# Expert logits from the unnormalised rows with centred gate weights, the softmax division in two steps, new round orders, and block tables made in PSUM

### What is the reference?

```python
# x: 16 batches of 128 rows of 128; ctx: 16 of 77 rows of 128
x = x + tanh(g_x) * xattn(layernorm(x), ctx)     # two attentions, each over the other's rows
                                                 # (77 rows interpolated to 128), mixed by a sigmoid gate
def ffn(x):                                      # on layernorm(x)
    xt = x.reshape(-1, 128)                      # 2048 tokens
    logits = xt @ gate_w.T + gate_b              # 8 experts
    top_v, top_i = top_k(logits, 2)
    act = (xt @ w0.T + b0) * silu(xt @ w1.T + b1)    # of the two chosen experts, 256 wide
    out = act @ w2.T + b2
    return (softmax(top_v) * out).sum(over the two)
x = x + tanh(g_f) * ffn(layernorm(x))
```

### What does the change do?

The transposes for the logits (D4) take `x_res` instead of the normalised rows, and the logit product uses gate weights from which the mean over the 128 features was taken (a product with a matrix of -1/128 and one addition); each logit is multiplied by the row's reciprocal deviation as VectorE reads it out of PSUM. The softmax division is one broadcast product for P1 and one for P2 in place of two each, and stands in the round of its reciprocal. The loops of all engines have another order: the positions, ranks and choice weights of a group come in one round with its logits, ScalarE copies x3T ahead of the probabilities, and the table of the Silu function is loaded after the loop. The products of the tables gain terms, so that PSUM holds the expert and the block's first row, and VectorE makes two operations of them; the early table moves to other columns of its bank. Twelve idle products ahead of the blocks are left out.

```diff
@@ -380,7 +381,8 @@
 
         @block.gpsimd
         def _(pool):
-            pool.memset(halfn[:, :], -0.5).then_inc(s_setup, 1)
+            pool.memset(halfn[:, :], -0.5)
+            pool.memset(mean_w[:, :], -1.0 / D).then_inc(s_setup, 1)
             pool.memset(one16[:, :], 1.0).then_inc(s_one, 1)
             pool.memset(ones[:, :], 1.0).then_inc(s_setup, 1)
             pool.memset(P1[:, :, :, S:128], 0.0).then_inc(s_setup, 1)
...
@@ -424,12 +426,12 @@
                     for k in range(2):
                         scatter_row(j, k)(g)
 
-            for i in range(13):
-                once(Lpw, i == 0, 0)
-                once(Lpw, i == 2, 2)
-                step(SC, i - 5)
-                step(Dpw, i - 3)
-                once(Lpw, i == 0, 1)
+            Lpw(0)
+            Lpw(1)
+            Lpw(2)
+            for i in range(NG + 2):
+                step(SC, i - 2)
+                step(Dpw, i)
 
             for j in range(NBLK):
                 if j >= NS:
...
@@ -546,21 +548,20 @@
                 act.wait_ge(s_gap, g + 1)
                 act.activation(lean[:, g, :, :], gap[:, g, :, :], ACT.Tanh, scale=0.5).then_inc(s_lean, 1)
 
-            for i in range(NG + 3):
-                step(B7, i - 3)
-                step(B2, i - 2)
-                once(act.preload_act_table, i == NG + 1, ACT.Silu)
-                step(A4, 2 * i - 2)
-                step(Wth, i - 5)
-                step(C2s, i - 3)
-                step(A2, i - 1)
-                step(C2t, i - 3)
+            for i in range(NG + 2):
                 step(A4, 2 * i - 1)
-                step(D5, i - 4)
-                step(B5, i - 2)
+                step(Lap, i)
+                step(Wth, i - 4)
                 once(copy_gate, i == 2)
+                step(B7, i - 2)
+                step(B2, i - 1)
+                step(A4, 2 * i)
+                step(C2s, i - 2)
+                step(D5, i - 3)
                 step(Dcp, i - 4)
-                step(Lap, i)
+                step(A2, i)
+                step(C2t, i - 2)
+                step(B5, i - 1)
 
 
             def F2(j):
...
@@ -575,14 +576,16 @@
 
 
             last = NG - 1
+            act.preload_act_table(ACT.Silu)
             Wth(last - 1)
+            D5(last)
+            Dcp(last - 1)
             F2(0)
-            D5(last)
+            Wth(last)
+            F2(1)
             Dcp(last)
-            F2(1)
             F5(0)
             F2(2)
-            Wth(last)
             for k in range(0, NBLK):
                 stage(F5, k + 1)
                 stage(F2, k + 3)
...
@@ -644,11 +647,11 @@
             def B3b(g):
                 p = g % 2
                 after("inverse")
-                for j in range(G):
-                    dve.tensor_scalar(P1[:, p, j, 0:S], P1[:, p, j, 0:S], rcp[:, g, j:j + 1], None, ALU.mult)
-                for j in range(G):
-                    ins = dve.tensor_scalar(P2[:, p, j, :], P2[:, p, j, :], rcp[0:S, g, G + j:G + j + 1], None, ALU.mult)
-                ins.then_inc(s_prob, 1)
+                dve.tensor_tensor(P1[:, p, :, 0:S], P1[:, p, :, 0:S],
+                                  rcp[:, g, 0:G].rearrange("p (j a) -> p j a", a=1).to_broadcast([128, G, S]), ALU.mult)
+                dve.tensor_tensor(P2[:, p, :, :], P2[:, p, :, :],
+                                  rcp[0:S, g, G:2 * G].rearrange("p (j a) -> p j a", a=1).to_broadcast([S, G, L]),
+                                  ALU.mult).then_inc(s_prob, 1)
 
             def C3a(g):
                 p = g % 2
...
@@ -703,12 +706,13 @@
             def batch_spread(v):
                 return v.rearrange("p (q a) -> p q a", a=1).to_broadcast([128, G, E])
 
-            def expert_row(v):
-                return v.rearrange("p (a e) -> p a e", a=1).to_broadcast([128, G, E])
-
             def Rlog(g):
                 dve.wait_ge(s_lg, g + 1)
-                did("logits", dve.tensor_tensor(lg[:, :, :], lg_ps, expert_row(gate_bB), ALU.add), s_lgr)
+                dve.wait_ge(s_rstd2, g + 1)
+                for j in range(G):
+                    ins = dve.scalar_tensor_tensor(lg[:, j, :], lg_ps[:, j, :], rstd[:, 1, G * g + j:G * g + j + 1], gate_bB,
+                                                   ALU.mult, ALU.add)
+                did("logits", ins, s_lgr)
 
             def other(v):
                 return v[:, :, 1::-1]
...
@@ -790,6 +794,10 @@
                     ins = dve.tensor_scalar(Wqk[:, n, :], W[w], shift[:, 2, n:n + 1], -SCALE, ALU.add, ALU.mult)
                 ins.then_inc(s_cen, 1)
 
+            def centre_gate():
+                dve.wait_ge(s_gmean, 1)
+                dve.tensor_tensor(gate_c[:, :], gate_wT, bank[7][:, 320:320 + E], ALU.add).then_inc(s_gatec, 1)
+
             def set_destinations():
                 dve.wait_ge(s_cst, 16)
                 did("counts", dve.tensor_copy(hot[:, 0, G, :], cst[:, C_BASE:C_BASE + E]))
...
@@ -800,64 +808,60 @@
 
             def early_counts():
                 dve.wait_ge(s_ecnt, 1)
-                link(dve.tensor_scalar(full_i[:, :], bank[0][0:E, 0:1], 1.0 / L, -0.498, ALU.mult, ALU.add))
+                link(dve.tensor_scalar(full_i[:, :], bank[0][0:E, 128:129], 1.0 / L, -0.498, ALU.mult, ALU.add))
                 dve.tensor_scalar(full[:, :], full_i[:, :], cst[0:E, C_LIST:C_LIST + 1], None, ALU.subtract).then_inc(s_etabv, 1)
 
             def early_experts():
 
                 dve.wait_ge(s_etab, 1)
                 dve.wait_ge(s_etabv, 1)
-                dve.tensor_scalar(taken[:, 0:1], bank[0][0:E, 1:2], float(K), None, ALU.min)
-                link(dve.tensor_tensor(taken[:, 1:2], bank[0][0:E, 1:2], full[:, :], ALU.subtract))
+                dve.tensor_scalar(taken[:, 0:1], bank[0][0:E, 129:130], float(K), None, ALU.min)
+                link(dve.tensor_tensor(taken[:, 1:2], bank[0][0:E, 129:130], full[:, :], ALU.subtract))
                 dve.scalar_tensor_tensor(taken[:, 2:3], taken[:, 1:2], float(K), taken[:, 0:1], ALU.min, ALU.subtract)
                 dve.tensor_scalar(cmp_e[:, :], cst[0:E, C_JS:C_JS + K], taken[:, 0:1], None, ALU.is_ge).then_inc(s_etabv, 1)
 
             def early_rows():
                 dve.wait_ge(s_etab, 2)
-                link(dve.tensor_copy(es_e[:, :, :].rearrange("p a j -> p (a j)"), bank[0][0:1, 16:16 + 2 * K]))
-                dve.tensor_scalar(e_i[:, 0:K], es_e[:, 0, :], E - 1.0, None, ALU.min)
-                link(dve.tensor_scalar(off_e[:, :], es_e[:, 0, :], float(LIST), None, ALU.mult))
-                link(dve.scalar_tensor_tensor(off_e[:, :], es_e[:, 1, :], float(L), off_e[:, :], ALU.mult, ALU.add))
-                link(dve.scalar_tensor_tensor(r_i[:, 0:K], cst[0:1, C_JS:C_JS + K], float(L), off_e[:, :], ALU.mult, ALU.add))
-                dve.sem_inc(s_etable, 1)
-
-            for i in range(NG + 3):
-                once(LSt, i == 0, 0)
-                if i == 0:
-                    centre_weights()
+                dve.tensor_scalar(e_i[:, 0:K], bank[0][0:1, 144:144 + K], E - 1.0, None, ALU.min)
+                dve.tensor_scalar(r_i[:, 0:K], bank[0][0:1, 144 + K:144 + 2 * K], float(L), None, ALU.mult).then_inc(s_etable, 1)
+
+            LSt(0)
+            centre_weights()
+            Lnb(0)
+            LSt(1)
+            for i in range(1, NG + 3):
+                once(early_experts, i == EARLY_G + 4)
+                step(C3a, i - 3)
+                step(Rlog, i - 4)
+                once(early_rows, i == EARLY_G + 4)
+                step(Rmax, i - 4)
+                step(C3b, i - 3)
+                step(Ridx, i - 4)
+                once(LSt, i == 2, 2)
+                step(Wgap, i - 4)
+                step(C3c, i - 3)
+                step(Roh, i - 4)
+                step(B1, i - 1)
+                step(Rboth, i - 4)
+                step(Dap, i - 4)
+                step(C5, i - 3)
+                step(Rcount, i - 4)
+                once(Lnb, i == 1, 1)
+                once(Lnb, i == 2, 2)
                 if i == 1:
+                    centre_gate()
                     set_destinations()
-                step(B3b, i - 2)
-                once(Lnb, i == 0, 0)
-                step(Rpos, i - 5)
-                once(early_counts, i == EARLY_G + 4)
-                step(Dap, i - 4)
-                step(C3a, i - 3)
-                once(LSt, i == 2, 2)
-                step(C3b, i - 3)
-                step(C3c, i - 3)
-                once(early_experts, i == EARLY_G + 4)
-                once(LSt, i == 0, 1)
-                step(B1, i - 1)
-                step(Rlog, i - 4)
-                step(Rmax, i - 4)
-                step(Ridx, i - 4)
-                step(C5, i - 3)
-                once(early_rows, i == EARLY_G + 4)
-                step(Wgap, i - 4)
-                step(Roh, i - 4)
+                step(Rlate, i - 4)
                 step(Dst, i - 3)
-                once(Lnb, i == 3, 2)
-                step(Rboth, i - 4)
-                step(Rcount, i - 4)
```

(98 more changed lines are left out.)

### What does the profiler show before the change?

One profiled execution on the slowest core, in us unless ns is written; L12 is line 12 of the kernel. 1 busy time (PEld: TensorE's weight loads), 2 busy tenths in 40 slices (PEclk: granted clock), 3 DMA queues, 4 the chain that ended last, 5 costly groups with the idle time before them and its releaser, 6 DMA issues.

```text
span 159.4 us, 3774 instructions
## 1 busy us (share of the span) xinstructions
PE 131.0 (82%) x1040; PEld 119.4 (75%) x1040; DVE 105.4 (66%) x510; ACT 89.6 (56%) x290; POOL 81.8 (51%) x95
## 2 busy tenths in 40 slices
PE   7978999989899885898268999999999999994000
PEld 7967989968688683765147999999999999993000
DVE  0544846898899996657707388677667666766561
ACT  3357698987697857223022467666767676761000
POOL 6230210116876774716870765665776667667400
PEclk9999999999999999557655599999999999999655
DMA  5999910001111101107970489799999978916487
GB/s 155 272 288 247 324 47 4 0 0 34 34 55 36 51 34 36 50 22 221 317 184 18 122 238 279 217 292 299 309 283 263 315 212 210 343 56 232 143 276 222
DMA packets 23066, 26.87 MB, mean 169 GB/s; under 512 B 3142, under 2 KB 15638, under 8 KB 22790
## 3 DMA queue, kind: packets, MB, share of 16 engines
q1 hardware_dynamic: 20342, 21.66, 46.9%
q0 software_dynamic: 2272, 4.72, 8.4%
q10 hardware_dynamic: 432, 0.25, 0.8%
HBM read 19.84 MB, written 6.78 MB: 167 GB/s over the span
## 4 chain that ended last, share of the span: by engine, by line
PE 43%; issue 15%; POOL 14%; DVE 10%; DMA 9%; ACT 4%; SPq 2%; DVEq 0%; POOLq 0%
PE bank L1184 11%; POOL y_rows L438 11%; PE bank L967 5%; PE bank L1195 4%; DMA xb<-xs_lists 4%; DMA y_rows<-yb,xb 3%; PE bank L1044 3%; POOL xs_lists L411 3%; PE bank L1046 2%; PE bank L1090 2%; DMA yin<-y_rows 2%; PE bank L1034 2%; PE bank L1022 2%; PE bank L1019 2%; DVE x_res L959 2%
## 5 line engine op out<-in xcount | busy, mean ns | idle before, releaser
L438 POOL DMA_INDIRECT y_rows<-yb,xb x39 | 37.3, 958 | 19.6 <-issue 13.1
L1184 PE MATMUL bank<-xT,wb 128*128 128x128 f32 x312 | 44.3, 288 | 0.0
L1184 PEld LDWEIGHTS bank<-xT,wb 128*128 128x128 f32 x312 | 40.4, 202 | 0.1
L411 POOL DMA_INDIRECT xs_lists<-rows,pos x32 | 31.9, 998 | 16.3 <-issue 11.7
L573 ACT ACTIVATE sl<-bank,wb 128x128 f32<-128x128 f32 x78 | 28.6, 367 | 15.7 <-PE bank L1184 11.6
L909 DVE SCALAR_TENSOR_TENSOR aT<-bank,wb,sl 128x128 f32<-128x128 f32 x78 | 23.6, 343 | 2.0 <-ACT sl L573 1.9
L1195 PE MATMUL bank<-w_f,aT 128*128 x156 | 23.7, 276 | 0.5 <-DVE aT L909 0.5
L917 DVE TENSOR_TENSOR yr<-bank,b_B 128x128 f32<-128x128 f32 x39 | 11.4, 292 | 16.2 <-PE bank L1195 15.9
L1195 PEld LDWEIGHTS bank<-w_f,aT 128*128 128x128 f32 x156 | 20.6, 192 | 0.7 <-issue 0.7
L568 ACT ACTIVATE xT<-bank 128x128 f32<-128x128 f32 x39 | 10.8, 277 | 11.4 <-PE bank L1173 11.2
L399 POOL TENSOR_TENSOR rstd<-var,halfn 128x2 f32<-128x2 f32 x8 | 6.0, 750 | 17.9 <-DVE var L692 17.7
(11 more groups left out here) (175 smaller groups left out, 262.6 us busy)
## 6 DMA issues: line engine op xcount, KB each, us to landing
wb<-in_w SPq DMA_DIRECT2D x39, 258.0 KB
xb<-xs_lists SPq DMA_DIRECT2D x39, 66.0 KB, 3.4
w_f<-in_w SPq DMA_DIRECT2D x1, 1024.0 KB, 12.0
yin<-y_rows SPq DMA_DIRECT2D x1, 1024.0 KB, 5.4
yin<-y_rows SPq DMA_DIRECT2D x4, 256.0 KB, 3.8
out<-x_res SPq DMA_DIRECT2D x4, 256.0 KB, 2.6
y_rows<-yb,xb POOLq DMA_INDIRECT x39, 3.7
xs_lists<-pad SPq DMA_DIRECT2D x8, 66.0 KB
```

The costliest lines, as they stand in the source:

```text
L411: pool.indirect_dma_start(xs, bass.IndirectOffsetOnAxis(ap=pos[:, g, k, j:j + 1], axis=0), rows[:, G * g + j, k, :], None).then_inc(s_scat ...
L438: pool.indirect_dma_start(ys, bass.IndirectOffsetOnAxis(ap=xb[:, j, D:D + 1].bitcast(I32), axis=0), yb[:, j, :], None).then_inc(s_land[j % ...
L1184: ins = pe.matmul(h_bank(j, h)[:, n * 128:n * 128 + 128], w, xT[:, j % 2, :], start=True, stop=True)
```

### How fast was the old version?

| what | value |
|---|---|
| median of 3 runs | 161.71 us (161.3 to 161.85) |
| profiled execution, its own time | 161.41 us |
| its span | 159.4 us |
| TensorE busy | 131.0 us (82%) |
| VectorE busy | 105.4 us (66%) |
| ScalarE busy | 89.6 us (56%) |
| GpSimd busy | 81.8 us (51%) |

### What happened to the run time?

Faster: a run takes 3.8% less time than it did.

The changed kernel takes 155.53 us (median of 4 runs, 154.37 to 156.95) where the kernel before takes 161.5 us on the same chips: a ratio of 0.9623, 95% interval 0.9529 to 0.9717. It is faster, by about 6 us. The profiled execution took 155.32 us, with a span of 153.4 us against 159.4.

A forecast was written before the change was run, and what follows sets the result against it. The prediction took VectorE to bound the rounds, with the larger gain between rounds and blocks: 161.7 us, less 1 (rounds' 2 us less 1 us at the start), less 7, gives 153.7 us, range 149.5 to 158.5.

The forecast's parts named there:

- -7 between the rounds and the blocks: Between rounds and blocks: earlier table, weights and row loads let the blocks start 6 to 8 us sooner, summed as 7.
- the early table is ready in time for the weights to travel ahead of the rows: Between rounds and blocks: table ready near 63 to 65 us instead of 70.7, weight loads going out while scatters still run.
- the Silu table's load: Between rounds and blocks: ScalarE's table load held the chain 1.16 us, with clock 0.61 after; now it comes after the loop.
- The rows are issued near 69: Before the blocks: first block's row loads issued near 69 us instead of 75.44, after the last early scatter lands.
- Give back 1 us at the start: At the start: 1 us lost because the second batch set's shift now comes after the first maxima.
- VectorE is the limit in the rounds, 2 us in six rounds: Rounds: VectorE busy 6.08 of 6.5 us, hardly changed; logit work leaving TensorE's chain saves 0.3 us in each of six.
- The way named for the slower side: Rounds: TensorE's probability step waits for ScalarE's x3T copy, rounds grow 1 us, time 164.7 us; chance of slower 0.09.
- The slow start of the blocks: First blocks on TensorE: eight products took 1.92 us against 0.89; perhaps 1 us comes back or is lost again.

### Why was the prediction right on the whole, and where its steps missed?

The prediction said 153.7 us, range 149.5 to 158.5, and faster; 155.53 was measured. Its sum was -2 us in the rounds, +1 at the start, -7 between the rounds and the blocks. That the sum came so near is in part luck. In the traces the start and the rounds together lost 3.0 us where 1 us was to be won; from the seventh group's probability transposes to the first block 7.7 us were won, and the blocks gave 1.3 us that the sum did not hold, which made up for half of it.

**The main cause is the one it named: the early table is ready in time for the weights to travel ahead of the rows.** The table stands at 66.12 us, ahead of the issue of the last early scatter at 69.08; before, it stood at 70.73, behind that scatter's issue at 67.39. So the six weight loads (1.5 MB) leave before the fifth group's scatters have landed, and the first block starts at 76.48 instead of 81.20. The experiment for this was made on the changed kernel with the layernorm shift of the second set of batches put first again, which mends a loss at the start (below). There, letting the weights wait for those scatters took the time from 151.53 to 155.54 us: 4.0 of the 9.1 us that this kernel wins over the one before.

The other part that the prediction named is the Silu table's load. In the kernel before, moving it alone behind the loop raised the granted clock from 60 to 70 us from 0.68 to 0.83 and took 160.6 to 157.44 us; the weights still left behind the scatters. In the new order, with the shift first, putting it back raised the median by 1.5 us (151.53 to 153.07), which the overlapping intervals do not set clear of noise. The two prices of the load differ with the order around it, so they do not add up with the 4.0 us to a whole.

**"The rows are issued near 69": missed by 5.6 us, without spoiling the sum.** The prediction had the loads of the first block rows leave near 69 us, once the last early scatter had landed. They were asked for at 74.62. It let the weights run ahead at no price. But with the weights behind, the last early scatter landed 2.27 us after it began to be issued, with the weights ahead 5.05 us. The Trainium skill, page "Trainium Kernel Development and Optimization", section Key Constraints, says that transfers issued from the SP, ACT and POOL queues run on the same 16 DMA engines and interleave; these two numbers agree. What paid for it is that the rows came last and alone, in 1.9 us instead of 5.72. With the shift put first again, the last early scatter was issued at 65.36 us instead of 69.08 and landed in 4.3 us, and the rows were asked for at 70.16. So 3.7 of the 5.6 us are the lost start, as it reached the scatters, and the slower landing covers the rest.

**"Give back 1 us at the start": 3.7 us in the trace, as a fall of the clock came on top.** The change computes the layernorm shift of the second set of batches behind the first maxima, and 1 us was put down for it. TensorE's first products on those rows did come 1.5 us later (14.84 instead of 13.29 with the shift first). As traces differ in when the work begins, the cost is read from TensorE's first products of weights (6.47 us in the changed kernel) to the first probability transposes: 10.83 us before and 10.83 to 11.39 in four traces with the shift first, 11.71 in two with the shift late where the clock held, and 14.60 in the changed kernel. So the lateness cost 0.9 us against the kernel before, as foreseen, and 2.9 us came on top. It was not foreseen that TensorE, having waited 1.81 us for these rows, would be granted 0.50 of its clock (1.2 instead of 2.4 GHz) from 16 us until 22 us. That is the larger loss: with the shift left late but 32 idle products in the wait the clock held (11.67 us on the same way) and the kernel took 151.94 us, with the shift put first again 151.53 us, against 155.53. The fall does not come in every execution. Two other kernels with the same start and the same wait of 1.81 us (one with the weights behind the scatters, one with the Silu load in the loop) kept the full clock when they were profiled, and had their first probability transposes at 18.16 and 18.04 us instead of 21.07. The Trainium skill, page "TensorE: Matmul & The Clock Gate", section "What's actually happening", says that the throttled clock is the default, that activity releases it, and that the number of matmuls run at the throttled clock at a kernel's start varies from run to run. The three traces agree in so far as the clock granted to the same instructions differed between executions.

**"VectorE is the limit in the rounds, 2 us in six rounds": the term was too large, because the limit moved.** The six rounds won 0.75 us (37.99 to 37.24), and 1.2 us (to 36.81) with the shift first. VectorE did lose its place in the chain of waits (3% of the span instead of 10%), but GpSimd's scatters took it (10% instead of 3%). Its timeline in the changed kernel, one round, has no wait other than the issue of its own work:

```profile
52.19 0.73 POOL L401 TENSOR_TENSOR rstd<-var,halfn 128x2 f32<-128x2 f32 x1
53.12 1.03 POOL L413 DMA_INDIRECT xs_lists<-rows,pos  x1 [0.20 <-issue]
54.46 1.18 POOL L413 DMA_INDIRECT xs_lists<-rows,pos  x1 [0.30 <-issue]
55.94 0.96 POOL L413 DMA_INDIRECT xs_lists<-rows,pos  x1 [0.31 <-issue]
57.20 0.96 POOL L413 DMA_INDIRECT xs_lists<-rows,pos  x1 [0.30 <-issue]
58.19 0.72 POOL L401 TENSOR_TENSOR rstd<-var,halfn 128x2 f32<-128x2 f32 x1
```

and VectorE, which since the change reads each logit with its row's reciprocal deviation, waits for GpSimd's power there, 0.30 us in this round and up to 0.99 us in another:

```profile
53.03 0.36 DVE L713 SCALAR_TENSOR_TENSOR lg<-bank,rstd,pack 128x8 f32<-128x8 f32 x2 [0.30 <-POOL rstd L401]
```

Four scatters and a power are 6.0 us, and so is the round. One more power of 0.69 us a round on GpSimd took the kernel with the shift first from 151.53 to 154.74 us, while VectorE's busy time over two rounds stayed at 11.1 us. The way named for the slower side, TensorE's probability step behind ScalarE's copy, did not show: rounds shortened.

**The slow start of the blocks**, where the first products ran at half clock, was left open at 1 us either way. In the traces it gave 2.2 us, about half because the last group's logits no longer stand between the first transposes and the first products (2.25 us before, 1.17 after). A wait for weights later in the blocks took 0.9 us back. The clock is still at 0.50 for the first two blocks. Ahead of that TensorE was busy only 0.69 and 0.68 us of each 2 us from 70 to 74 us, with a wait of 1.91 us for the eighth group's mix, which stands behind VectorE's wait of 0.65 us for GpSimd's power.

What stays open: how often the clock falls at the start in executions that are not profiled. The times hint that it is common in the changed kernel: putting the shift first wins 3.2 us by the ratios (0.9623 to 0.9423 of about 161 us), as much as lies between the two traced starts (21.07 and 17.77 us). But only traces show the first probability transposes. It stays open, too, what the logits' new path, the joined softmax products and the loss of twelve idle products are each worth: no run takes them apart.

### What carries over to other kernels?

When transfers are asked for late, look at what is asked for just ahead of them: a small table that is ready a few microseconds sooner can put a large load in front of the wait and leave the short load that ends the wait alone on the engines. Order within a round decides who waits, so after reordering look for the engine that now has no gaps but its own issue; here GpSimd, busy 5.3 us of 6.5, was a limit that its busy share did not show. A wait of TensorE is not priced by its length alone: where the clock fell behind that of 1.81 us, the way to the next mark was 2.9 us longer than where it held. Read the granted clock behind a wait, and if it fell, try idle products in the wait before moving work.

### What did the runs show of the hardware that was not expected?

A wait of 1.81 us at the start was followed by half clock for some 6 us in one traced execution and by full clock in two others of kernels with the same instructions up to there. The last early scatter (128 rows of 132 numbers) landed 2.27 us after the start of its issue in the two traces where the weights were made to wait for it, and 2.5 us in the kernel before. Beside 1.5 MB of weights whose issue began 2.2 to 2.4 us ahead of it, it took 5.03 to 5.09 us in four traces and 4.3 us in one; where the weights had 3.5 us of a lead it took 3.8 us.
